# Experts of a Perceiver layer: tokens stationary and weights moving, hidden units turned by DMA, gate weight applied before the down-projection

## The diff under test

The experts are run with the two shared halves first and the eight routed ones after. For the hidden units the tokens are stationary (two blocks of 128) and 352 weight columns move, so the result has tokens in partitions. The gate weight of each token is then applied in the product of silu and up-projection, in place of the constant. The two fp16 parts, padded with zeros from 352 to 384 columns, are turned by one DMA transpose per expert (12 blocks of 128x128), issued on the SP queue ahead of the next weight loads, into space that the attention used. The down-projections of all experts are summed in two PSUM banks, and VectorE adds them to the output once at the end. The matmuls of the down-projection are as before.

```diff
...
 HT = [128, 128, 96]
+HPAD = 384
+SHARED = ALLE - NE
 WQG = 4
...
         buf = pool_of(tail)
-        silu = buf("silu", [P, 2, TOK], fp32)
-        h32 = buf("h32", [P, 2, TOK], fp32)
-        h16 = buf("h16", [P, 2, 2, len(HT), TOK], fp16)
+        h32 = buf("h32", [P, QT, HID], fp32)
+        h16 = buf("h16", [P, 2, 2, QT, HPAD], fp16)
         tail.close()
+        hT = [t[:, :, :, :].rearrange("p a c q -> p (a c q)")[:, 0:2 * QT * HPAD].rearrange(
+            "p (w t j q) -> p w t j q", w=2, t=QT, j=len(HT)) for t in (aq, ak)]
         bank = [stack.enter_context(nc.psum_tensor(f"bank{i}", [P, 512], fp32)) for i in range(8)]
...
         stage_in = [s.stage_in0, s.stage_in1, s.stage_in2, s.stage_in3, s.stage_in4, s.stage_in5]
+        h_turned = [s.h_turned0, s.h_turned1]
         gu_in, wd_in = [s.gu_in0, s.gu_in1], [s.wd_in0, s.wd_in1]
...
         def experts(eng, expert):
-            expert(0, 0, True, False)
-            expert(1, 1, False, False)
-            with eng.Fori(2, NE - 1, 2) as e0:
+            expert(0, 0)
+            expert(1, 1)
+            with eng.Fori(2, ALLE - 2, 2) as e0:
                 for a in range(2):
-                    expert(e0 + a, a, False, False)
-            expert(NE, 0, False, False)
-            expert(NE + 1, 1, False, True)
+                    expert(e0 + a, a)
+            expert(ALLE - 2, 0)
+            expert(ALLE - 1, 1)
+        def is_first(e):
+            return isinstance(e, int) and e == 0
+        def is_last(e):
+            return isinstance(e, int) and e == ALLE - 1
+        def later(e, least):
+            return not isinstance(e, int) or e >= least
         @block.sync
...
                 sp.dma_start(wd_raw[a][0:HT[2], 2, :], w_d[2 * P:HID, :]).then_inc(wd_in[a], 16)
+            def load_hidden(e, a):
+                if e < SHARED:
+                    c = slice(e * HID, (e + 1) * HID)
+                    load_gate_up(a, sw_gate[:, c], sw_up[:, c])
+                else:
+                    load_gate_up(a, w_gate[e - SHARED], w_up[e - SHARED])
+            def load_output(e, a):
+                if e < SHARED:
+                    load_down(a, sw_down[e * HID:(e + 1) * HID, :])
+                else:
+                    load_down(a, w_down[e - SHARED])
+            def turn_hidden(e, a):
+                if e >= 2:
+                    sp.wait_ge(s.d_psum, (e - 1) * QT)
+                sp.wait_ge(s.h_kept, (e + 1) * QT)
+                sp.dma_start_transpose(hT[a].rearrange("p w t j q -> p (w t j) q"),
+                                       h16[:, a, :, :, :].rearrange("p w t n -> p (w t n)")
+                                       ).then_inc(h_turned[a], 16)
             for e in range(2):
-                load_gate_up(e, w_gate[e], w_up[e])
-                load_down(e, w_down[e])
-            with sp.Fori(2, NE - 1, 2) as e0:
-                for a in range(2):
-                    e = e0 + a
-                    sp.wait_ge(s.gu_lo, e - 1)
-                    row = bass.ds(e, 1)
-                    load_gate_up(a, w_gate[row].rearrange("a d n -> (a d) n"),
-                                 w_up[row].rearrange("a d n -> (a d) n"))
-                    sp.wait_ge(s.wd_lo, e - 1)
-                    load_down(a, w_down[row].rearrange("a d n -> (a d) n"))
-            for e in range(NE, ALLE):
-                a, c = e % 2, slice((e - NE) * HID, (e - NE + 1) * HID)
-                sp.wait_ge(s.gu_lo, e - 1)
-                load_gate_up(a, sw_gate[:, c], sw_up[:, c])
-                sp.wait_ge(s.wd_lo, e - 1)
-                load_down(a, sw_down[c, :])
-            sp.wait_ge(s.moe_acc, ALLE * QT)
+                load_hidden(e, e)
+                load_output(e, e)
+            sp.wait_ge(s.gu_lo, 1)
+            load_hidden(2, 0)
+            sp.wait_ge(s.h_pad, 1)
+            for e in range(ALLE):
+                turn_hidden(e, e % 2)
+                if e + 3 < ALLE:
+                    sp.wait_ge(s.gu_lo, e + 2)
+                    load_hidden(e + 3, 1 - e % 2)
+                if e + 2 < ALLE:
+                    sp.wait_ge(s.wd_lo, e + 1)
+                    load_output(e + 2, e % 2)
+            sp.wait_ge(s.moe_acc, QT)
             sp.dma_start(out.rearrange("b (t p) d -> p (b t) d", p=P), x1[:, :, :]).then_inc(s.out_done, 16)
...
                                    op=ALU.mult).then_inc(s.a_norm, 1)
+            pool.wait_ge(s.an_kept, CT)
+            pool.memset(h16[:, :, :, :, HID:HPAD], 0.0).then_inc(s.h_pad, 1)
             ln_pool(2)
...
                 if expert_used:
-                    act.wait_ge(s.h_psum, (e - 1) * len(HT))
+                    act.wait_ge(s.h_psum, (e - 1) * QT)
                 for w in range(2):
...
                                 accum_out=gsum[:, t:t + 1]).then_inc(s.g_exp, 1)
-            def expert(e, a, first, last):
-                for j, rows in enumerate(HT):
-                    u = e * len(HT) + j
-                    b = (a * len(HT) + j) % 2
+            def expert(e, a):
+                for t in range(QT):
+                    u = e * QT + t
                     act.wait_ge(s.h_psum, u + 1)
-                    if not first or j >= 2:
-                        act.wait_ge(s.h_full, u - 1)
-                    act_.activation(silu[0:rows, b, :], bank[b][0:rows, 0:TOK], ACT.Silu, scale=1.0 / WS
+                    if later(e, 1):
+                        act.wait_ge(s.h_kept, u - QT + 1)
+                    act_.activation(h32[:, t, :], bank[t][:, 0:HID], ACT.Silu, scale=1.0 / WS
                                     ).then_inc(s.h_silu, 1)
                     act.wait_ge(s.h_full, u + 1)
-                    if not first and j == 0:
-                        if not isinstance(e, int) or e >= 2:
-                            act.wait_ge(s.d_psum, (e - 1) * QT)
-                    act_.activation(h16[0:rows, a, 0, j, :], h32[0:rows, b, :], ACT.Copy).then_inc(s.h_hi, 1)
-                    if j == 0 and not first and not last:
+                    if t == 0 and later(e, 2):
+                        act.wait_ge(h_turned[a], 8 * (e - a))
+                    act_.activation(h16[:, a, 0, t, 0:HID], h32[:, t, :], ACT.Copy).then_inc(s.h_hi, 1)
+                    if t == 0 and later(e, 1) and not is_last(e):
                         gu_hi(e + 1, 1 - a, True)
-                if not isinstance(e, int) or e >= 2:
+                if later(e, 2):
                     wd_hi(e, a, True)
...
                 then(vec.tensor_tensor(comb[:, t, 0:NE], pick[:, t, 0, :], probs[:, t, :], ALU.mult))
-            def down(e, at):
+            def expert(e, a):
+                at = NE + e if isinstance(e, int) and e < SHARED else bass.ds(e - SHARED, 1)
                 for t in range(QT):
-                    dve.wait_ge(s.d_psum, e * QT + t + 1)
-                    vec.scalar_tensor_tensor(out=x1[:, t, :], in0=bank[6 + t][:, :], scalar=comb[:, t, at],
-                                             in1=x1[:, t, :], op0=ALU.mult, op1=ALU.add
-                                             ).then_inc(s.moe_acc, 1)
-            def expert(e, a, first, last):
-                for j, rows in enumerate(HT):
-                    u = e * len(HT) + j
-                    b = (a * len(HT) + j) % 2
+                    u = e * QT + t
                     dve.wait_ge(s.h_silu, u + 1)
-                    if not first or j >= 2:
-                        dve.wait_ge(s.h_hi, u - 1)
-                    vec.scalar_tensor_tensor(out=h32[0:rows, b, :], in0=bank[2 + b][0:rows, 0:TOK], scalar=1.0 / WS,
-                                             in1=silu[0:rows, b, :], op0=ALU.mult, op1=ALU.mult
+                    vec.scalar_tensor_tensor(out=h32[:, t, :], in0=bank[2 + t][:, 0:HID],
+                                             scalar=comb[:, t, at:at + 1] if isinstance(at, int) else comb[:, t, at],
+                                             in1=h32[:, t, :], op0=ALU.mult, op1=ALU.mult
                                              ).then_inc(s.h_full, 1)
                     dve.wait_ge(s.h_hi, u + 1)
-                    vec.tensor_tensor(h16[0:rows, a, 1, j, :], h32[0:rows, b, :], h16[0:rows, a, 0, j, :],
+                    vec.tensor_tensor(h16[:, a, 1, t, 0:HID], h32[:, t, :], h16[:, a, 0, t, 0:HID],
                                       ALU.subtract).then_inc(s.h_kept, 1)
-                    if first and j < QT:
-                        gate_shares(j)
-                    if j == 0 and not first and not last:
+                    if is_first(e):
+                        gate_shares(t)
+                    if t == 0 and later(e, 1) and not is_last(e):
                         gu_lo(e + 1, 1 - a)
-                if not isinstance(e, int) or e >= 2:
+                if later(e, 2):
                     wd_lo(e, a)
-                if not first:
-                    down(e - 1, bass.ds(e - 1, 1))
             experts(dve, expert)
-            down(ALLE - 1, slice(ALLE - 1, ALLE))
```

(57 more changed lines are left out.)

## What the kernel has to compute

```python
x = x + xattn(layernorm(x), ctx_1024, ...)     # x: 256 x 512, context: 4096 x 256, 16 heads of 128
x = x + attn(layernorm(x), ...)                # 16 heads of 32
x = x + ffn(layernorm(x), ...)
# ffn: 8 routed experts (top 2), each 512 -> 352 -> 512, and one shared expert of 704 = 2 x 352 units
g = silu(einsum('td,edh->teh', x, w_gate)) * einsum('td,edh->teh', x, w_up)
routed = einsum('teh,ehd,te->td', g, w_down, comb)
shared = (silu(x @ sw_gate) * (x @ sw_up)) @ sw_down
out = routed + shared
```

## Where the time went without the edit

| | |
|---|---|
| timed runs | 1031.8, 1032.23, 1033.44 us |
| span of the profiled execution | 1042.8 us |
| TensorE matmul busy over the span | 995.8 us (95%) |
| VectorE, ScalarE busy | 784.7 us (75%), 776.0 us (74%) |
| expert stage (hidden matmuls alone from about 930 us on) to the end | 113 us |
| 966 to 978 us: TensorE, VectorE, ScalarE busy | 12.00, 8.91, 6.42 us |
| 966 to 978 us: granted clock, DMA share, GB/s | 1.00, 0.58, 183 |
| VectorE accumulation of a down-projection, 128x512 | 739 ns |
| VectorE and ScalarE steps on 128x256 hidden units | 0.37 to 0.43 us |
| TensorE's idle time from 930 us on by what ended it: VectorE accumulation, VectorE product | 1.0 us, 0.5 us |

### One profiled run, no edit

How to read it: one execution, slowest core, us unless ns; L and a number is a source line. 1 busy time by engine, 2 the same in 40 slices (tenths; PEclk the granted TensorE clock), 3 DMA queues, 4 the chain that set the end, 5 groups by cost and what they waited for, 6 DMA issues and landing times.

```text
span 1042.8 us, 22043 instructions
## 1 busy us (share of the span) xinstructions
PE 995.8 (95%) x8236; PEld 747.8 (72%) x8236; DVE 784.7 (75%) x1106; ACT 776.0 (74%) x1401; POOL 426.9 (41%) x299
## 2 busy tenths in 40 slices
PE   5896999999999998999899999999998999989998
PEld 3554677787877776778677777787787675477775
DVE  3776888888888787788687888888798266456775
ACT  2675998989889897899798988988895225434452
POOL 1674555555555554555454555555540003300000
PEclk9998999999999999999999999999999999999999
DMA  7121100000000000000000000000044531004550
GB/s 300 42 82 40 42 2 2 1 1 0 0 0 0 0 0 2 1 1 1 3 1 1 1 0 0 0 1 1 2 171 174 168 130 38 1 4 137 170 191 21
DMA packets 24063, 45.10 MB, mean 43 GB/s; under 512 B 1792, under 2 KB 12032, under 8 KB 23488
## 3 DMA queue, kind: packets, MB, share of 16 engines
q1 hardware_dynamic: 24000, 44.19, 12.4%
HBM read 43.66 MB, written 0.52 MB: 42 GB/s over the span
## 4 chain that ended last, share of the span: by engine, by line
PE 83%; DVE 5%; ACT 3%; issue 3%; POOL 3%; DMA 2%; SPq 0%; ACTq 0%; POOLq 0%; DVEq 0%
PE bank L1278 10%; PE bank L1281 10%; PE bank L1280 10%; PE bank L1129 7%; PE bank L1131 7%; PE bank L1130 7%; PE bank L1248 5%; PE bank L1250 5%; PE bank L1249 5%; PE bank L1188 3%; PE bank L1229 2%; PE bank L1387 1%; PE bank L1165 1%; PE bank L1346 1%; PE bank L1453 1%
## 5 line engine op out<-in xcount | busy, mean ns | idle before, releaser
L1278 PE MATMUL bank<-ctx_hi,p 128*128 128x257 f16 x1024 | 282.0, 275 | 0.9 <-DVE tn L941 0.5
L1281 PE MATMUL bank<-ctx_hi,p 128*128 128x257 f16 x1024 | 279.7, 273 | 0.0
L1280 PE MATMUL bank<-ctx_lo,p 128*128 128x256 f16 x1024 | 278.2, 272 | 0.0
L533 POOL TENSOR_TENSOR r_key<-norm,half_neg 128x4 f32<-128x4 f32 x128 | 222.7, 1739 | 103.0 <-DVE norm L905 100.7
L525 POOL TENSOR_TENSOR ksq<-ksq 128x512 f16<-128x512 f32 x128 | 164.6, 1286 | 242.1 <-ACT ksq L627 242.1
L662 ACT ACTIVATE scores<-bank,r_key 128x256 f32<-128x256 f32 x512 | 200.9, 486 | 0.0
L896 DVE SCALAR_TENSOR_TENSOR k<-bank,k 128x512 f16<-128x512 f32 x128 | 88.3, 690 | 128.2 <-ACT k L638 126.4
L929 DVE TENSOR_TENSOR p<-scores,p 128x1024 f16<-128x1024 f32 x128 | 155.8, 1217 | 3.6 <-ACT p L648 3.5
L921 DVE TENSOR_TENSOR scores<-scores,maxrow 128x1024 f32<-128x1024 f32 x128 | 157.2, 1228 | 0.6
L674 ACT ACTIVATE scores<-scores 128x1024 f32<-128x1024 f32 x128 | 138.0, 1078 | 11.0 <-DVE scores L921 10.8
L1248 PE MATMUL bank<-q,k 128*128 (+1 forms) x512 | 140.9, 275 | 0.5 <-ACT scores L662 0.5
(11 more groups left out here) (160 smaller groups left out, 1681.8 us busy)
## 6 DMA issues: line engine op xcount, KB each, us to landing
gu_raw<-in_L_ffn_w_gate_dram SPq DMA_DIRECT2D x8, 704.0 KB, 5.1
gu_raw<-in_L_ffn_w_up_dram SPq DMA_DIRECT2D x8, 704.0 KB, 7.4
stage<-in_L_xattn_Wq_dram SPq DMA_DIRECT2D x4, 1024.0 KB, 6.3
stage<-in_ctx_dram SPq DMA_DIRECT2D x4, 1024.0 KB, 13.5
wo_x<-in_L_xattn_Wo_dram SPq DMA_DIRECT2D x1, 4096.0 KB, 15.2
wd_raw<-in_L_ffn_w_down_dram SPq DMA_DIRECT2D x8, 512.0 KB, 5.4
stage<-in_L_xattn_Wk_dram SPq DMA_DIRECT2D x2, 1024.0 KB, 8.1
stage<-in_L_xattn_Wv_dram SPq DMA_DIRECT2D x2, 1024.0 KB, 5.4
```

Source lines behind the costliest of these rows:

```text
L533: pool.tensor_tensor(out=r_key[:, a, :], in0=norm[:, a, :], in1=half_neg[:, 0:PER], op=ALU.pow).then_inc(s.r_ready, 1)
L1278: mm(dst[:, 0:CD + 1], p16[:, a, 0, kt, cols], ctx_hi[:, tile, 0:CD + 1], start=j == 0 and kt == 0, stop=False)
L1280: mm(dst[:, 0:CD], p16[:, a, 0, kt, cols], ctx_lo[:, tile, :], start=False, stop=False)
L1281: last = mm(dst[:, 0:CD + 1], p16[:, a, 1, kt, cols], ctx_hi[:, tile, 0:CD + 1], start=False, stop=j == NCH - 1 and kt == PER - 1)
```

## On the chip

The edit saved 0.79% of the run time.

The changed kernel takes 1025.39 us (median of 6 runs, 1024.22 to 1025.99); the kernel before took 1033.24 us over its 6 runs in the same comparison. The ratio is 0.9921, 95% interval 0.9907 to 0.9934: 7.8 us faster.

The account below looks back on a forecast made before the run. TensorE was taken to set the pace in the experts' stage, busy all 12.00 us of a 12 us stretch. The terms -5.6 - 2 + 2.5 gave about -5 us: 1027 us, range 1020 to 1050, faster 0.57, same 0.07, slower 0.36.

Parts of the forecast that it names:

- The steady state: TensorE's hidden matmuls in the experts' stage: an expert goes from 11.7 to 11.0 us, 5.6 us less over eight experts.
- The vector accumulations: VectorE loses two accumulations of 0.74 us per expert, off the path, though at the end TensorE waited 1.0 us for one.
- The transpose: New DMA transpose of 384 KB per expert: estimated 5 us, with 7 us left, so hidden in the steady state.
- The rival, a transpose too slow to hide: Transpose takes 12 us, over the 7 us left: 1.6 us more per expert, about 1047 us in all; slower 0.36.
- The start: Start of the experts' stage: expert 1 up to 4 us earlier, about half eaten by the transpose; -2 in the sum.
- The early release of the first block: Expert 0's first block releases ScalarE and VectorE before its second, bringing expert 1 forward by up to 4 us.
- The end: Last activation to last down-projection: 4.9 us becomes about 2 us vector work plus 5 us transpose, 2 to 3 us more.

## Looking back

### Why the prediction was right, and which of its terms were off

The main cause: TensorE is the engine that does not idle in the steady part of the experts' stage, and the change gives it fewer columns to stream. Before, an expert's 352 hidden units were three blocks of stationary weights (128, 128 and 96), and the block of 96 streamed its 256 tokens at the same price as a full one, 0.11 us a matmul. With tokens stationary and 352 weight columns moving nothing is paid for the empty 32. An expert fell from 11.75 to 11.06 us. With 384 columns moving instead, which is the old number of columns in the new form, an expert took 11.69 us and the whole kernel 1032.78 us, a ratio of 0.9995 to the kernel before (0.9977 to 1.0012). In its trace the experts' stage took back 5.3 of the 7.4 us; the rest of the median went with a lower granted clock in most of its runs.

- **The steady state was forecast as 0.7 us per expert, 5.6 us over eight.** Measured: 0.69 us per expert, and 5.6 us from the first down-projection to the last activation. Scaling the distance between matmuls by columns was right: 0.15 us.
- **The vector accumulations were taken to be off the path.** In the steady state they were. With the gate weight applied late again and VectorE adding every expert's down-projection, the kernel took 1025.68 us against 1025.39 us, an expert 11.05 us, and TensorE never waited for an addition.
- **The transpose was estimated at 5 us and hidden in the steady state, with 7 us left for it.** The mechanism held, the size was off: it lands 3.7 us after its issue, 6.5 us are left, 2.8 us are to spare. Scaling a weight load by bytes and adding an allowance overestimated it by 1.3 us.
- **That place is kept by the order on the queue.** With the transposes issued behind the weight loads the kernel took 1046.45 us: 10.7 us of further waits and about 5.3 us of lost clock. The rival, a transpose too slow to hide, described what happens then, but its sum left out the clock, and it doesn't add up as it stands: half of the excess of 12 us over 7 is 2.5 us per expert and not 1.6, and even with 1.6 its terms (eight times 1.6, less 5.6, plus 10) give 1049 us and not 1047.
- **The start was forecast 2 us earlier, out of 4 us less the transpose.** It was 2.8 us. Before, TensorE's way to the first down-projection led over three vector steps with two gate shares between them (7.5 us from the first activation) and 5.3 us of matmuls. Now it leads over two vector steps with one share between them (5.9 us) and 3.8 us of transpose. The early release of the first block, which the prediction named as the cause, is worth 1.1 us: with both blocks signalled only after the second, the last activation came 1.1 us later. Without it the start would still be 1.7 us earlier. It did not even bring ScalarE's first activation forward (13.4 us after VectorE's first add of the self-attention's output, 13.2 us before), as ScalarE comes to it from its exponentials and a table load of 1.28 us. So the cause given for this term explains the smaller part of it, and that the size came near is in part luck. How the other 1.7 us divide between the shorter chain and the fewer columns was not tested.
- **The end was forecast 2 to 3 us later.** It was 1.0 us, 5.9 us from last activation to last down-projection instead of 4.9. This is the term that was mis-sized most: the transpose was 1.3 us shorter than estimated, and the sum used 2.5 us where its own parts (2 + 5 - 4.9) give 2.1. But another profiled execution of the same kernel needed 1.7 us more there, as TensorE fell to half clock.

The sum was -5.6 - 2 + 2.5 = -5 us; measured in the traces it is -5.6 - 2.8 + 1.0 = -7.4 us, and -7.8 us by the timed runs. The forecast of 1027 us was 1.6 us too high. The change itself was under-forecast by more, 2.7 us: 0.8 us at the start, 1.5 us at the end, and 0.4 us that the traces don't account for. The number came closer than that because the kernel before, timed again beside the changed one, took 1033.24 us, 1.0 us more than the forecast started from.

### What to carry to other kernels

Where TensorE sets the pace, count the columns that stream: a last block that fills only part of the stationary side costs as much as a full one, and putting the ragged dimension on the moving side gets that part back. A transpose that this makes necessary is free only while it is issued as soon as its data is there and ahead of bulk loads on the same queue; find the time between the moment it can go out and the moment it is wanted, and compare it with a measured landing. At the ends of a stage nothing hides it, so both ends need a term of their own, and a wait there can cost more than its length if the clock falls after it.

### What the runs showed of the hardware

- A DMA transpose of 384 KB from SBUF to SBUF, twelve blocks of 128x128 two-byte elements in one instruction, landed 3.65 to 3.8 us after its issue in nine of ten cases, also where the last load, issued 5.5 us before it, was still 1.7 us from landing; the tenth took 4.1 us. With the next loads issued 0.6 to 5 us ahead of it, it took 5.6 to 9.2 us behind 2.1 MB and 5.0 us behind 0.7 MB. The Trainium skill, "Advanced Engine Details and Errata", section "X-Bar Transpose (TRN2)", calls such transposes as fast as regular DMAs and expects 350 to 400 GB/s. No run here shows that, and for this transfer the measurement decides: 384 KB in 3.65 us are 108 GB/s with the latency in it, and in 2 us while the last transpose was under way the DMA engines were fully busy (share 1.05) at 195 GB/s, where weight loads before the change moved 183 GB/s at a share of 0.58. The ten transposes also add 15680 packets under 512 bytes to the profile (17472 against 1792), about 250 bytes in each.

```profile
1013.00:1015.00 2.00, 0.40 (x2) 0.00 (x0) 0.96 (x2) 0.00 (x0) 0.00 (x0) 1.00 1.05 195
```

- TensorE's granted clock fell to half (1.2 of 2.4 GHz) after only 2.1 us of idle in two profiled executions, and stayed full after the same idle in five others, the first profile of the changed kernel among them. It fell 1.1 to 1.3 us after work had resumed, held for eight matmuls of the down-projection, and cost 1.7 us. What decides between the two is not shown. In the kernel with late transposes it fell three times in the experts' stage, in or right after waits of 4.0, 2.2 and 3.0 us, about 5.3 us lost in all.
- The kernel before, in its one profiled execution, stood still twice within the cross-attention, for 2.8 and 3.2 us, with no wait of its own program behind it, and TensorE's clock was at half right after each, another 1.7 us each time. With an opening 2.3 us longer this is why the two spans differ by 19 us where the runs differ by 7.8 us, and why a stage should be compared from its own mark.
